# Products that nobody reads, put into TensorE's waits between the attention stage and the row stage of a two-layer gated block

## The diff under test

A helper `busy` issues products of a constant tile of ones with itself into PSUM bank `st_ps[2]`: 128 columns each, or 512 columns each when wide. Nothing waits for them and nothing reads their result. 9 narrow ones stand at the end of steps 1, 4 and 5 of the last attention iteration (27 in all). 18 wide ones stand ahead of the wait for the maximum, 2 ahead of the product that spreads it, 12 ahead of the wait for the scales, and 3 in each of the row iterations 2, 3 and 4, between the quantized rows' transposes and their product. The wait `s_glob, 13` is moved behind the two waits that stood after it and behind the 12.

```diff
+        def busy(pe, n, wide=False):
+
+            for _ in range(n):
+                if wide:
+                    pe.matmul(st_ps[2][:, :].rearrange("p (r c) -> p r c", c=P), onesb[:, :],
+                              onesb[:, :].unsqueeze(1).broadcast_to([P, 4, P]), start=True, stop=True)
+                else:
+                    pe.matmul(st_ps[2][:, 0:P], onesb[:, :], onesb[:, :], start=True, stop=True)
+
         def tensor_attention(pe):
...
                     if isinstance(b, int) and b == NB - 1:
                         row_weights(u)
+                    if b == LAST and u in (1, 4, 5):
+                        busy(pe, 9)
...
         def tensor_rows(pe):
+            busy(pe, 18, wide=True)
             pe.wait_ge(s_glob, 5)
             pe.transpose(misc[0:1, 0:P], am1[:, 0:1], ident[:, :]).then_inc(s_glob, 1)
+            busy(pe, 2, wide=True)
             pe.wait_ge(s_glob, 7)
             pe.matmul(misc[:, P:P + 1], ones[0:1, :], row1[:, 0:1], start=True, stop=True).then_inc(s_glob, 1)
-            pe.wait_ge(s_glob, 13)
             pe.wait_ge(s_row, ROW_DONE)
             pe.wait_ge(d_w, N_W * 16)
+            busy(pe, 12, wide=True)
+            pe.wait_ge(s_glob, 13)
...
                     pe.wait_ge(r_q, B + 1)
                     wait(pe, r_cq, B)
                     transposes(tq_ps[:, :].bitcast(BF16), yq_low[q], identb, r_tq)
+                    if n < MM1:
+                        busy(pe, 3, wide=True)
```

## The computation

```python
x = x + tanh(g_xattn[0]) * attention(layernorm(x), ctx, w_qkv, w_proj, b_proj)   # 16 heads, 256 + 120 keys
x = x + tanh(g_ffn[0]) * ternary_ffn(layernorm(x), weight, bias)
x = x + tanh(g_xattn[1]) * recurrence(layernorm(x), ctx, W_in, b_in, g_res, g_init)
x = x + tanh(g_ffn[1]) * int8_ffn(layernorm(x), rhs)

# ternary_ffn: one scale for the whole input
i_scale = max(abs(x)) / 127.0
q_input = clip(round(x / i_scale), -128.0, 127.0)
out = einsum('bsk,ok->bso', q_input, q_weight) * w_scale * i_scale + bias
```

## Where the time went without the edit

| | us |
|---|---|
| median of 3 executions (lowest, highest) | 1093.32 (1092.88, 1097.19) |
| the profiled execution, its own time | 1093.88 |
| the profiled execution, its span | 1092.1 |
| TensorE matmul busy in the span | 1029.8 (94%) |
| VectorE busy in the span | 875.0 (80%) |
| ScalarE busy in the span | 794.0 (73%) |
| from the first quantized product to the end of its bias part, on the chain of waits | 904.89 to 906.35 |
| TensorE busy, 895 to 900 | 0.74 |
| TensorE busy, 970 to 980 | 9.54 |

### Profiler output for the unedited kernel

How to read it: one execution, slowest core, us unless ns; L and a number is a source line. 1 busy time by engine, 2 the same in 40 slices (tenths; PEclk the granted TensorE clock), 3 DMA queues, 4 the chain that set the end, 5 groups by cost and what they waited for, 6 DMA issues and landing times. The chain is left out here.

```text
span 1092.1 us, 26149 instructions
## 1 busy us (share of the span) xinstructions
PE 1029.8 (94%) x8522; PEld 706.0 (65%) x8522; DVE 875.0 (80%) x2218; ACT 794.0 (73%) x1731; POOL 699.0 (64%) x1348
## 2 busy tenths in 40 slices
PE   4799999999999999999999999999999967999994
PEld 3356666666666666666666666666666545888873
DVE  6767888878888878888887888888778765999996
ACT  3367777777777777777777777777777647999983
POOL 6556666666666666666666666666665214677776
PEclk8799999999999999999999999999999987999997
DMA  7775555655555556555556555555555210233232
GB/s 147 102 114 110 116 108 107 106 105 106 113 114 108 106 106 110 111 111 108 115 113 111 109 109 108 109 112 111 100 101 92 57 33 25 69 105 102 96 112 78
DMA packets 140906, 111.29 MB, mean 102 GB/s; under 512 B 15650, under 2 KB 136932, under 8 KB 140772
## 3 DMA queue, kind: packets, MB, share of 16 engines
q1 hardware_dynamic: 140068, 109.07, 49.6%
q10 hardware_dynamic: 704, 0.55, 0.3%
HBM read 30.33 MB, written 16.32 MB: 43 GB/s over the span
## 5 line engine op out<-in xcount | busy, mean ns | idle before, releaser
L932 DVE TENSOR_REDUCE neg<-ms_ps 128x1 f32<-128x376 f32 x1024 | 526.5, 544 | 160.1 <-PE ms_ps L692 154.3
L1022 ACT ACTIVATE probs<-st_ps 128x512 f32<-128x512 f32 x768 | 442.5, 603 | 25.2 <-PE st_ps L682 24.6
L692 PE MATMUL ms_ps<-qk 96*128 96x376 bf16 x1024 | 334.4, 327 | 11.6 <-DMA qk<-parts 5.7
L682 PE MATMUL st_ps<-qk 99*128 99x256 bf16 x1536 | 294.9, 274 | 0.7 <-DMA qk<-negT 0.7
L682 PEld LDWEIGHTS st_ps<-qk 99*128 99x128 bf16 x1536 | 133.7, 98 | 125.8 <-issue 41.4
L707 PE MATMUL pv_ps<-probs,v 128*32 128x256 f32 (+1 forms) x3072 | 194.4, 383 | 0.0
L730 PE MATMUL misc<-xnT,wqkvT 128*128 128x256 f32 x512 | 154.9, 386 | 1.7 <-DVE wqkvT L814 0.9
L692 PEld LDWEIGHTS ms_ps<-qk 96*128 96x128 bf16 x1024 | 98.8, 97 | 76.6 <-DVE neg L932 49.6
L707 PEld LDWEIGHTS pv_ps<-probs,v 128*32 128x32 f32 (+1 forms) x3072 | 96.1, 110 | 55.8 <-ACT probs L1022 12.3
L552 POOL TENSOR_SCALAR parts<-qk 128x632 bf16<-128x632 f32 x63 | 45.7, 725 | 125.1 <-ACT qk L1090 125.1
L730 PEld LDWEIGHTS misc<-xnT,wqkvT 128*128 128x128 f32 x512 | 92.1, 194 | 6.5 <-ACT qk L1070 1.8
(11 more groups left out here) (201 smaller groups left out, 1757.0 us busy)
## 6 DMA issues: line engine op xcount, KB each, us to landing
qk<-parts SPq DMA_DIRECT2D x253, 94.0 KB, 3.6
qk<-parts SPq DMA_DIRECT2D x128, 158.0 KB, 3.6
qk<-parts SPq DMA_DIRECT2D x256, 64.0 KB, 3.5
out_dram<-xn SPq DMA_DIRECT2D x32, 256.0 KB, 2.2
xs<-in_x SPq DMA_DIRECT2D x31, 256.0 KB, 2.9
cx<-in_ctx SPq DMA_DIRECT2D x32, 240.0 KB, 4.0
recurrence_input<-u_in SPq DMA_DIRECT2D x32, 120.0 KB, 2.8
plug<-plugs SPq DMA_DIRECT2D x32, 120.0 KB, 3.4
```

Source lines behind the costliest of these rows:

```text
L682: mm = pe.matmul(st_ps[u % SR][:, j * S:(j + 1) * S], k6[0:KM, r, h, k * P:(k + 1) * P], q6[0:KM, r, h, :], start=True, stop=True)
L692: pe.matmul(ms_ps[t][:, 0:KEYS], q6[0:KR, r, h % HU, t * P:(t + 1) * P], k6[0:KR, r, h % HU, 0:KEYS], start=True, stop=True).then_inc(s_ms, 1)
L932: dve.tensor_reduce(neg[:, m, t, h % HU:h % HU + 1], ms_ps[t][:, 0:KEYS], AX.X, ALU.max, negate=True).then_inc(s_red, 1)
L1022: act.activation(probs[:, u % PR, :], st_ps[u % SR][:, :], ACT.Exp).then_inc(s_exp, 1)
```

## On the chip

New time over old: 0.9969, so close to no change.

| | before | changed |
|---|---|---|
| median of 20 executions each, us | 1094.24 | 1091.12 |
| lowest and highest, us | 1092.33 to 1097.19 | 1089.04 to 1094.28 |
| the profiled execution, its own time, us | 1093.88 | 1090.61 |
| the profiled execution, its span, us | 1092.1 | 1088.8 |

The ratio is 0.9969 with a 95% interval of 0.996 to 0.9978: the kernel became 0.31% faster, some 3.4 us (0.0031 x 1094.24), with 2.4 to 4.4 us in the interval. The three executions of before that were known earlier had a median of 1093.32, 0.9 us under that of all twenty.

What follows compares the result with a forecast made beforehand. One dependent chain through all engines was taken to bound the hand-over from attention to row stage, with TensorE mostly at half clock. Savings of 4.2 us less 0.4 for fillers left 3.8: 1089.6 us, range 1087.8 to 1092.2.

Steps and rivals of the forecast that it cites:

- the first recurrence product: First products of the recurrence in the row stage: from 2.07 to 1.13 us at full clock, 0.9 us saved.
- The projection: Last projection in the hand-over, eight products: from 3.32 us, mostly at half clock, to about 1.8 us, 1.5 us saved.
- The two small products of the scale: Two small TensorE products for the global scale in the hand-over: 0.3 us saved at full clock.
- The first quantized product with its transposes: Row stage: the first quantized product, 1.46 us, saves 0.7 us at full clock and its transposes 0.2 us.
- The recurrence's transposes: Transposes for the first recurrence in the row stage: from 1.04 to 0.46 us at full clock, 0.6 us saved.
- A cost that was over-sized: Hand-over: fillers reaching past their gaps, a wide one about 0.21 us at full clock; 0.4 us taken off the gain.
- The fall at the end: Near 909 us, TensorE waiting without fillers: clock falls again, the recurrence's 1.5 us stay lost, 1091 us; no separate chance.
- The strongest way to be slower: Clock falls despite fillers; wide ones cost 0.43 us each, chain delayed about 4 us: 1097 us; slower by over 0.5%, chance 0.04.

Runs made afterwards that it cites:

- the early ones alone: The changed kernel with only the 27 narrow fillers of the last attention iteration, the 41 wide ones out: 1093.91 us, ratio 1.0000 to the kernel before.
- the late ones alone: The changed kernel with only the 41 wide fillers of the row stage, the 27 narrow ones out: 1093.12 us, ratio 0.9991 to the kernel before.

## Afterwards

### Why the prediction was right, and what in it was not

Forecast were 1089.6 us, no change beyond 0.5%, and 3.8 us of gain. Measured were 1091.12 us (1094.24 before), a ratio of 0.9969, some 3.4 us of gain. The range of 1087.8 to 1092.2 held it. The forecast started from 1093.32 us, the median of three executions, which accounts for 0.9 of the 1.5 us by which it was too low.

**Main cause.** The fillers keep TensorE's clock at full level (2.4 GHz) where it fell to half (1.2 GHz), and real products on the one chain through all engines get shorter. In the profile before, the granted clock is 0.79 from 891 to 892, 0.50 from 892 to 895, 1.00 from 895 to 898 while TensorE waits, and 0.50 again from 899 to 915; in the changed kernel's it is 1.00 from 888 to 916. The stretch from attention's last weighted-value products to the end of the first recurrence product went from 30.76 to 26.99 us, and all behind it stayed the same (174.84 and 174.83). With the same 68 fillers at the same places, but one column in each, the ratio was 1.0002 and the stretch 30.59 us. The wait that moved in the diff and the mere presence of added instructions therefore do not bring the gain. This fits what the Trainium skill says in "TensorE: Matmul & The Clock Gate", section "What's actually happening": the throttled level is the default, and activity releases it.

**The sum, term by term.** The projection was to save 1.5 us and saved 1.37 (from its start to VectorE's update, 3.37 to 2.00). Its length at full clock had been put at 1.8 us, from a product of four at 1.13; two of these make 2.26, and the first recurrence product's two halves 1.13 + 0.86, close to the 1.96 that the projection took. The two small products of the scale were to save 0.3 and did (1.36 to 1.06, from the start of the maximum's transpose to the scale). The first quantized product with its transposes was to save 0.9 and saved 0.76 (2.86 to 2.10, from the transposes' start to VectorE's update), the first recurrence product 0.9 and saved 1.01 with its first additions (2.07 + 0.50 to 1.13 + 0.43). These make 3.44, and with the next term 3.75 of the 3.77 measured.

**A term that was mis-sized.** The recurrence's transposes were to save 0.6 us and saved 0.31 (1.15 to 0.84, to the start of ScalarE's copy). The forecast set the first ones at half clock (1.04) against later ones at full (0.46), but the first ones at full clock took 0.66, 0.46 less than their whole 1.12 before. And they ended at 910.31, while ScalarE, still in two activations issued ahead, began the copy at 910.49. A chain that becomes faster on one engine meets the next engine's own work.

**A cost that was over-sized.** 0.4 us were taken off for fillers that reach past their gaps. The projection starts 4.64 us after the last weighted-value products, against 4.63 before; taking out the nine wide fillers of the row iterations changed the way to the recurrence product by 0.02 us. Fillers that nearly fill their gap were all but free; the eighteen, put at 3.8 us, took 4.05 and still ended 0.54 before the maximum. The terms came to 0.45 us less than the 4.2 forecast, and this cost to 0.4 less, so that the 3.8 us met the 3.77 of the profile by luck as much as by the sum.

**The fall at the end, given as a weaker outcome.** That the clock falls again in the wait ahead of the first recurrence transposes, without fillers there, did not happen in the two profiled executions of the changed kernel (busy 0.97 of 3 us in one, and still 1.00). It did happen in both kernels with a part of the fillers: without the 27 narrow ones the recurrence product took 1.41 us and its second half 1.71, without the nine in the row iterations 2.08. Without the nine all 12 executions have a mean granted clock of 0.977 to 0.980. Between the changed kernel and the one without the narrow fillers TensorE's program there is the same. So the hold hangs on more than the work in that wait. The Trainium skill says in "TensorE: Matmul & The Clock Gate", section "What's actually happening", that the monitor's window runs freely and does not start with the kernel, so that equal code can meet it at another phase. No trace here shows the monitor, but the unequal outcomes agree with it. The 1091 us given for this weaker outcome is the measured median all the same; whether the fall is in the median execution is open.

**Why the median gains less than the profile.** The profiled stretch gained 3.77 us, the medians differ by 3.12. Of 32 executions of the changed kernel 10 had a mean clock of 0.979 or less and a median of 1093.67 us, 19 had 0.982 or more and 1090.00. One part of that spread arises before the change acts: in the eight profiles (before, changed and variants) the last weighted-value products of attention start at 885.84 to 887.66. The mean clock of the ten is about that of the kernel without the nine fillers, where it fell ahead of the recurrence (0.977 to 0.980, median 1093.07 us). That speaks for the same fall, but it is argued and not shown: none of the ten was profiled. With eight more wide fillers in that wait no execution of 7 had a mean clock under 0.981 (by chance about once in 14 times, as 22 of the 32 have that without them), and the median was 1090.02 against 1091.49 beside it, with overlapping intervals.

**The strongest way to be slower** was a clock that falls in spite of the fillers, so that wide ones delay the chain by 4 us. With the 27 narrow fillers out, the eighteen wide ones did start at half clock. They took 4.72 us, and the transpose behind them came 7.44 us after the projection's start against 7.76 before: no loss, since they bring the clock back while they run.

### What to carry to other kernels

Where one chain through several engines leaves TensorE mostly waiting, look at the granted clock by stretch, and price each real product on the chain at both levels from rows. Here the full gain came only with fillers from the first fall to the point where real work held the clock: the early ones alone and the late ones alone brought 0 and 0.1%, neither told from nothing, all together 0.3%. A rescue that is followed by a fall can be given back by a later return. Prove the cause with fillers of one column, which keep every instruction and take most of the work out, and look at their clock as well: here 27 of them still held it through the projection.

### What the runs showed of the hardware that was not expected

Nine products of one column with 128 x 128 weights, at each of three places (about 0.38 us each time), were enough to keep the granted clock at 1.00 through the projection, where it was 0.50 without them: TensorE was busy for 2.65 us from 888 to 892 with them, 1.94 without. One profile shows it, so chance is not excluded.

The half clock before was not one stretch. The clock came back at 895, behind the slow projection, stayed at full through 3 us in which TensorE did nothing, and fell within 898 to 899. With only the early fillers, and with those of one column, it held through the projection, but then fell within 896 to 897, and came back within 917 to 918 and not within 915 to 916, though the quantized products, the transposes and the first recurrence product were the same. So a gain early in such a chain can cost nearly as much behind it; these are two profiles, one of each kernel.

The clock held with TensorE busy 0.97 us of 3 in the changed kernel (908 to 911), and fell after 0.89 us of the same 3 in the kernel without the narrow fillers, and after 1.30 in the one without the nine of the row iterations. Busy time alone, in a stretch of that size, did not decide it.
